# Layer norms of a two-layer decoder: epsilon through the aggregation, two banks and two engines for the turned tiles, bias and key copies after the norm

**Trace summary.** The page is one execution under the profiler, slowest core; times in us unless marked ns, Lnnn a source line. Parts: engine busy times, 40 slices in busy tenths (PEclk is TensorE's granted clock), DMA queues, the critical chain, the costliest instruction groups (busy, mean ns, idle before and its releaser), DMA issues.

```text
span 186.8 us, 3376 instructions; the slowest of 8 cores (184.0 to 186.8 us)
## 1 busy us (share of the span) xinstructions
PE 171.9 (92%) x1211; PEld 122.7 (66%) x1211; DVE 107.3 (57%) x302; ACT 103.3 (55%) x247; POOL 77.3 (41%) x145
## 2 busy tenths in 40 slices
PE   7759999999999889998999879899999999899992
PEld 2336676777664547967999556546565556599992
DVE  2416576666714365566965745499887111476665
ACT  3236586666842455455975544746675863373340
POOL 2303377666653239953930202299930000133340
PEclk9999999999999999999999999999999999999998
DMA  5799998200000000000000240000000000000000
GB/s 102 208 413 365 307 337 284 76 33 0 0 0 4 0 0 0 4 0 0 4 0 2 69 171 4 0 0 0 4 0 0 4 0 0 0 4 0 2 4 28
DMA packets 2564, 11.32 MB, mean 61 GB/s; under 512 B 274, under 2 KB 787, under 8 KB 1780
## 3 DMA queue, kind: packets, MB, share of 16 engines
q1 hardware_dynamic: 2548, 11.11, 18.1%
HBM read 10.98 MB, written 0.13 MB: 59 GB/s over the span
## 4 chain that ended last, share of the span: by engine, by line
PE 68%; DVE 11%; ACT 8%; DMA 5%; POOL 4%; issue 2%; SPq 1%; DVEq 0%
PE PP L235 63%; DMA pack_xw<-in_xw 5%; DVE e_max L1589 3%; POOL a_probs L391 3%; PE PP L510 2%; DVE a_negmax L1261 2%; ACT a_probs L974 2%; PE PP L657 2%; ACT e_probsT L1179 1%; PE PP L459 1%; DVE pack_start L1416 1%; POOL rstd L354 1%; DVE a_probsT L1268 1%; ACT a_qk_high L967 1%; ACT b_probs L1047 1%
## 5 line engine op out<-in xcount | busy, mean ns | idle before, releaser
L354 POOL TENSOR_TENSOR rstd<-var_eps,minus_half 128x2 f32<-128x2 f32 (+1 forms) x7 | 5.3, 752 | 51.3 <-DVE var_eps L1205 45.7
L235 PE MATMUL PP<-ones_for_clock 128*128 128x512 bf16 x95 | 25.1, 401 | 1.3 <-POOL ones_for_clock L376 1.3
L1179 ACT ACTIVATE e_probsT<-PP 128x512 f32<-128x512 f32 x32 | 17.8, 601 | 7.7 <-PE PP L235 7.3
L391 POOL TENSOR_SCALAR a_probs<-a_probs,a_recip 128x256 f32<-128x256 f32 x32 | 14.9, 483 | 13.1 <-DVE a_recip L1273 13.0
L1589 DVE TENSOR_REDUCE e_max<-PP 128x2 f32<-128x1024 f32 x16 | 19.0, 1219 | 1.8 <-PE PP L235 1.6
L974 ACT ACTIVATE a_probs<-PP,a_negmax 128x256 f32<-128x256 f32 x32 | 14.8, 475 | 7.3 <-DVE a_negmax L1261 7.3
L235 PEld LDWEIGHTS PP<-ones_for_clock 128*128 128x128 bf16 x95 | 9.1, 102 | 12.9 <-issue 5.1
L1416 DVE SCALAR_TENSOR_TENSOR pack_start<-PP,router,pack_start 128x128 f32<-128x128 f32 x50 | 14.3, 344 | 5.2 <-PE PP L235 5.0
L235 PEld LDWEIGHTS PP<-e_q_with_max,e_k_stacked 128*128 128x128 f32 x64 | 9.2, 188 | 6.6 <-issue 3.7
L235 PE MATMUL PP<-e_q_with_max,e_k_stacked 128*128 128x256 f32 x64 | 13.0, 309 | 0.2 <-ACT e_probsT L1179 0.2
L444 POOL TENSOR_TENSOR hidden<-silu,up 128x256 f32<-128x256 f32 x9 | 6.7, 740 | 14.7 <-ACT silu L1096 14.7
(11 more groups left out here) (258 smaller groups left out, 435.7 us busy)
## 6 DMA issues: line engine op xcount, KB each, us to landing
c_w<-in_w SPq DMA_DIRECT2D x2, 1024.0 KB, 15.1
pack_fw<-in_fw SPq DMA_DIRECT2D x1, 1104.0 KB, 29.2
f_gate<-in_fg SPq DMA_DIRECT2D x1, 1088.0 KB, 22.0
f_up<-in_fu SPq DMA_DIRECT2D x1, 1088.0 KB, 5.4
pack_cw<-in_cw SPq DMA_DIRECT2D x1, 1028.0 KB, 18.4
pack_ew<-in_ew SPq DMA_DIRECT2D x1, 838.0 KB, 20.5
a_wqk<-in_wqk SPq DMA_DIRECT2D x1, 768.0 KB, 11.8
pack_aw<-in_aw SPq DMA_DIRECT2D x1, 768.0 KB, 13.4
```

The lines of the kernel that those rows point to most:

```text
L235: return mm_(o, l, r, start=first, stop=last)
L391: last = nc.gpsimd.tensor_scalar(PA[h % 4][:, cs], PA[h % 4][:, cs], RECA[:, 2 * h + i:2 * h + i + 1], 1.0, ALU.mult, ALU.mult)
L1179: A(PTE[k][:, 2 * j * N:(2 * j + 2) * N], pb(turned_bank(u)), ACT.Exp, scale=1.0 / math.sqrt(EY)).then_inc(S["e_exp"], 1)
```

**Starting point.**

| | before |
|---|---|
| time, median of 3 runs (lowest, highest) | 188.27 us (188.01, 191.3) |
| the profiled execution's own time | 188.63 us |
| its span on the slowest core, core 3 | 186.8 us |
| spans of the 8 cores | 184.0 to 186.8 us |
| granted TensorE clock of the 8 cores | 0.997 to 1.000 |
| busy: PE / PEld / DVE / ACT / POOL | 92 / 66 / 57 / 55 / 41 % |
| the chain that ended last: PE / DVE / ACT / DMA / POOL | 68 / 11 / 8 / 5 / 4 % |

**Task.**

```python
def _layernorm(x, axis=-1, eps=1e-05):
    m = jnp.mean(x, axis=axis, keepdims=True)
    v = jnp.var(x, axis=axis, keepdims=True)
    return (x - m) / jnp.sqrt(v + eps)

x = x + _L0_attn_ref(_layernorm(x), ...)              # norm a: 16 heads
x = x + _L0_xattn_ref(ctx_768, _layernorm(x), ...)    # norm b, then a second layer norm inside
x = x + _L0_ffn_ref(_layernorm(x), ...)               # norm c: 8 experts
x = x + _L1_attn_ref(_layernorm(x), ...)              # norm d: one head
x = x + _L1_xattn_ref(_layernorm(x), ctx_768, ...)    # norm e: 16 heads, biases, an MLP
x = x + _L1_ffn_ref(_layernorm(x), ...)               # norm f: 16 experts and a shared one
```

**Modification.** The statistics of a tile get a third triple (count 0, mean 0, sum of squares D x eps), written once at the start, so that the aggregation gives var + eps; the separate addition goes, except in norm b, whose two nested norms need another formula. Each aggregation waits for its own tile's statistics alone. The negated mean is made behind a wait for `norm_var`. In norms b, d, e and f the tiles are turned into two banks, ScalarE copies tile 0 and VectorE tile 1. `plus_bias` waits for VectorE's normalised tile. One key copy of ScalarE (`e_high_keys(1)`) goes from before norm c to behind its normalisation. In norm f VectorE first copies tile 0 from PSUM and normalises it from SBUF. The matmuls of ones ahead of the norms become 12 to 11 (b), 3 to 0 (c), 8 to 6 (e) and 12 to 9 (f).

```diff
-        st, mv = sb("bn_parts", 8 * 6), sb("bn_mean_var", 8 * 2)
+        st, mv = sb("bn_parts", 8 * 9), sb("bn_mean_var", 8 * 2)
 # GpSimd
             def plus_bias(layer):
                 k = nth(BIASED, layer)
+                pool.wait_ge(S["norm_xn"], nth(LAYERS, layer))
...
-            inverse_roots(rs[:, 0:NT], vs[:, 0:NT], S["norm_var"], nth(LAYERS, "c"), S["norm_rstd"])
+            inverse_roots(rs[:, 0:NT], mv3[:, 0:NT, 1], S["norm_var"], nth(LAYERS, "c"), S["norm_rstd"])
 # TensorE
-            def front(layer, bank, c0=0):
+            def front(layer, *banks):
                 for i in range(NT):
                     pe.wait_ge(*((S["norm_xn"], nth(LAYERS, layer)), (S["norm_act"], 2 * nth(LAYERS, layer)))[i])
-                    last = turn(pb(bank, c0 + i * P, c0 + (i + 1) * P), xn[:, i * D:(i + 1) * D], ident)
+                    last = turn(pb(banks[i], i * P, (i + 1) * P), xn[:, i * D:(i + 1) * D], ident)
                 last.then_inc(S["norm_xt"], 1)
...
-            keep_clock(3, 12)
-            front("b", 6)
-            pe.wait_ge(S["b_lt"], 1)
+            keep_clock(3, 11)
+            front("b", 6, 4)
+            pe.wait_ge(S["b_lt"], 2)
...
-                keep_clock({"c": 2, "f": 6}[L], {"c": 3, "f": 12}[L])
-                front(L, 7)
-                pe.wait_ge(S["experts_xh"], nth(EXPERTS, L))
+                keep_clock({"c": 2, "f": 6}[L], {"c": 0, "f": 9}[L])
+                front(L, 7, {"c": 7, "f": 5}[L])
+                pe.wait_ge(S["experts_xh"], {"c": 1, "f": 3}[L])
...
-            front("d", 7)
-            pe.wait_ge(S["d_xf"], 1)
+            front("d", 7, 5)
+            pe.wait_ge(S["d_xf"], 2)
...
-            keep_clock(3, 8)
-            front("e", 7)
-            pe.wait_ge(S["e_xf"], 1)
+            keep_clock(3, 6)
+            front("e", 7, 6)
+            pe.wait_ge(S["e_xf"], 2)
 # ScalarE
-            A(LT[:, :], pb(6, 0, N), ACT.Identity, scale=col("xw", "gcol", 2, 3),
+            A(LT[:, 0:P], pb(6, 0, P), ACT.Identity, scale=col("xw", "gcol", 2, 3),
               bias=col("xw", "gcol", 3, 4)).then_inc(S["b_lt"], 1)
...
             def experts(L, inner):
                 normalise(L)
+                if L == "c":
+                    e_high_keys(1)
                 act.wait_ge(S["norm_xt"], nth(LAYERS, L))
-                A(XH[:, :], pb(7, 0, N), ACT.Copy).then_inc(S["experts_xh"], 1)
-                A(XF[:, :], pb(7, 0, N), ACT.Copy).then_inc(S[f"{L}_xf"], 1)
+                n = N if L == "c" else P
+                A(XH[:, 0:n], pb(7, 0, n), ACT.Copy).then_inc(S["experts_xh"], 1)
+                A(XF[:, 0:n], pb(7, 0, n), ACT.Copy).then_inc(S[f"{L}_xf"], 1)
...
             e_high_keys(0)
-            e_high_keys(1)
             experts("c", C_INNER)
...
-            A(XF[:, :], pb(7, 0, N), ACT.Copy).then_inc(S["d_xf"], 1)
+            A(XF[:, 0:P], pb(7, 0, P), ACT.Copy).then_inc(S["d_xf"], 1)
 # (the same for e_xf)
 # VectorE
             def variance(layer):
-                o.wait()
-                for i in range(NT):
-                    last = V.bn_aggr(mv3[:, i, :], st3[:, i, :])
-                o.did(last)
-                o.wait()
-                add_eps(layer).then_inc(S["norm_var"], 1)
+                parts = 6 if layer == "b" else 9
+                o.wait(o.k - 1)
+                o.did(V.bn_aggr(mv3[:, 0, :], st3[:, 0, 0:parts]))
+                o.wait(o.k - 1)
+                last = V.bn_aggr(mv3[:, 1, :], st3[:, 1, 0:parts])
+                if layer == "b":
+                    o.did(last)
+                    o.wait()
+                    last = V.tensor_scalar(vs[:, 0:NT], mv3[:, 0:NT, 1], 1.0 + LN_EPS, LN_EPS * LN_EPS, ALU.mult, ALU.add)
+                last.then_inc(S["norm_var"], 1)
+                dve.wait_ge(S["norm_var"], nth(LAYERS, layer))
                 V.tensor_scalar(negmean[:, 0:1], mv3[:, 1, 0:1], -1.0, None, ALU.mult).then_inc(S["norm_negmean"], 1)
 
             def normalise(layer):
                 if layer == "f":
-                    V.tensor_copy(xt(0), pb(0, 0, D))
+                    o.did(V.tensor_copy(xt(0), pb(0, 0, D)))
+                    o.wait()
                 dve.wait_ge(S["norm_rstd"], nth(LAYERS, layer))
-                V.tensor_scalar(xn[:, 0:D], pb(0, 0, D) if layer == "f" else xt(0), mv3[:, 0, 0:1], rs[:, 0:1], ALU.subtract,
+                V.tensor_scalar(xn[:, 0:D], xt(0), mv3[:, 0, 0:1], rs[:, 0:1], ALU.subtract,
                                 ALU.mult).then_inc(S["norm_xn"], 1)
...
+            V.memset(st3[:, :, 6:8], 0.0)
+            V.memset(st3[:, 0:NT, 8:9], D * LN_EPS)
+            o.did(V.memset(st3[:, NT:NT + MT, 8:9], DC * LN_EPS))
...
+            dve.wait_ge(S["norm_xt"], nth(LAYERS, "b"))
+            V.tensor_scalar(LT[:, P:N], pb(4, P, N), col("xw", "gcol", 2, 3), col("xw", "gcol", 3, 4), ALU.mult,
+                            ALU.add).then_inc(S["b_lt"], 1)
...
+                else:
+                    dve.wait_ge(S["norm_xt"], nth(LAYERS, L))
+                    V.tensor_copy(XH[:, P:N], pb(5, P, N)).then_inc(S["experts_xh"], 1)
+                    V.tensor_copy(XF[:, P:N], pb(5, P, N)).then_inc(S["f_xf"], 1)
+                    dve.wait_ge(S["experts_xh"], 3)
...
             normalise("d")
+            dve.wait_ge(S["norm_xt"], nth(LAYERS, "d"))
+            V.tensor_copy(XF[:, P:N], pb(5, P, N)).then_inc(S["d_xf"], 1)
             e_whole_keys(GY - 1)
...
             normalise("e")
+            dve.wait_ge(S["norm_xt"], nth(LAYERS, "e"))
+            V.tensor_copy(XF[:, P:N], pb(6, P, N)).then_inc(S["e_xf"], 1)
```

More of the change, by code:

```diff
@@ L100, in decoder @@
         XB = sb("x_plus_bias", NT * D)
-        st, mv = sb("bn_parts", 8 * 6), sb("bn_mean_var", 8 * 2)
-        st3 = st[:, :].rearrange("p (t s) -> p t s", s=6)
+        st, mv = sb("bn_parts", 8 * 9), sb("bn_mean_var", 8 * 2)
+        st3 = st[:, :].rearrange("p (t s) -> p t s", s=9)
         mv3 = mv[:, :].rearrange("p (t s) -> p t s", s=2)
@@ L381, in _ @@
             po.wait()
-            inverse_roots(rs[:, 0:NT], vs[:, 0:NT], S["norm_var"], nth(LAYERS, "a"), S["norm_rstd"])
-            inverse_roots(rs[:, NT:NT + MT], vs[:, NT:NT + MT], S["x_var"], 1, S["x_rstd"])
+            inverse_roots(rs[:, 0:NT], mv3[:, 0:NT, 1], S["norm_var"], nth(LAYERS, "a"), S["norm_rstd"])
+            inverse_roots(rs[:, NT:NT + MT], mv3[:, NT:NT + MT, 1], S["x_var"], 1, S["x_rstd"])
             inverse_roots(RR[:, 0:8], SS[:, 0:8], S["x_ss"], 1, S["x_rr"])
@@ L421, in _ @@
             split(FGH, FGL, FGR, "fg_in", "fg_split", 0, STG // 2)
-            inverse_roots(rs[:, 0:NT], vs[:, 0:NT], S["norm_var"], nth(LAYERS, "d"), S["norm_rstd"])
+            inverse_roots(rs[:, 0:NT], mv3[:, 0:NT, 1], S["norm_var"], nth(LAYERS, "d"), S["norm_rstd"])
             plus_bias("d")
-            inverse_roots(rs[:, 0:NT], vs[:, 0:NT], S["norm_var"], nth(LAYERS, "e"), S["norm_rstd"])
+            inverse_roots(rs[:, 0:NT], mv3[:, 0:NT, 1], S["norm_var"], nth(LAYERS, "e"), S["norm_rstd"])
             plus_bias("e")
@@ L434, in _ @@
             split(FUH, FUL, FUR, "fu_in", "fu_split", 0, STG)
-            inverse_roots(rs[:, 0:NT], vs[:, 0:NT], S["norm_var"], nth(LAYERS, "f"), S["norm_rstd"])
+            inverse_roots(rs[:, 0:NT], mv3[:, 0:NT, 1], S["norm_var"], nth(LAYERS, "f"), S["norm_rstd"])
             for q, (n, _) in enumerate(F_INNER):
@@ L584, in _ @@
             pe.wait_ge(loaded["start"], 16)
-            front("a", 7)
+            front("a", 7, 7)
             keep_clock(0, 4)
@@ L699, in route @@
                 def route():
-                    pe.wait_ge(S[f"{L}_xf"], 1)
+                    pe.wait_ge(S[f"{L}_xf"], {"c": 1, "f": 2}[L])
                     for i in range(NT):
@@ L1145, in _ @@
             act.wait_ge(S["norm_xt"], nth(LAYERS, "e"))
-            A(XF[:, :], pb(7, 0, N), ACT.Copy).then_inc(S["e_xf"], 1)
+            A(XF[:, 0:P], pb(7, 0, P), ACT.Copy).then_inc(S["e_xf"], 1)
             act.wait_ge(S["e_kprep"], 1)
@@ L1199, in _, with statistics, variance @@
             o = Own(dve, vector_own)
-            def add_eps(layer):
-                if layer == "b":
[L1204 to L1210, removed]
-                o.wait()
-                for i in range(NT):
-                    last = V.bn_aggr(mv3[:, i, :], st3[:, i, :])
-                o.did(last)
-                o.wait()
-                add_eps(layer).then_inc(S["norm_var"], 1)
+            def statistics(layer, i):
+                o.did(V.bn_stats(st3[:, i, 0:6], pb(i, 0, D) if layer == "f" else xt(i)))
+            def variance(layer):
+                parts = 6 if layer == "b" else 9
[3 more added lines that the diff above has]
+                last = V.bn_aggr(mv3[:, 1, :], st3[:, 1, 0:parts])
+                if layer == "b":
+                    o.did(last)
[3 more added lines that the diff above has]
+                dve.wait_ge(S["norm_var"], nth(LAYERS, layer))
```

(10 more changed lines are left out.)

**Outcome.** New time over old: 0.9881, so faster.

| | before | after |
|---|---|---|
| time, median of 6 runs (lowest, highest) | 188.14 us (187.9, 191.3) | 186.66 us (185.97, 189.09) |
| the profiled execution's own time | 188.63 us | 186.17 us |
| its span on the slowest core | 186.8 us | 184.3 us |
| mean of the 8 cores' spans | 185.19 us | 182.73 us |
| granted TensorE clock of the 8 cores | 0.997 to 1.000 | 0.998 to 1.000 |

The ratio of the times after to before is 0.9881, with a 95% interval of 0.9838 to 0.9923; times 188.14 us that is 185.9 us (185.1 to 186.7). The ratio leaves out the slow executions (191.3 us before, 188.84 and 189.09 us after), which the medians of all six contain.

A forecast was written before the change was run, and what follows sets the result against it. It took TensorE to bound the long stages, but a serial chain over four engines each stage's start; norm gains summed to 2.5 us, taken as 2.4, giving 185.9 us, range 185.1 to 187.2.

The forecast's parts named there:

- what leaves a norm's chain leaves the end: Stage starts: a serial chain over VectorE, GpSimd, ScalarE and TensorE bounds; time taken from it shortens the whole kernel.
- The sum by stages: Norms b to f: gains of b 0.3, c 0.7, d 0.5, e 0.45, f 0.55, together 2.5 us.
- The 0.1 us that it took off: Whole kernel: 2.4 us taken instead of the summed 2.5, as two copies must now be awaited.
- For norm a it forecast nothing: Norm a: no gain, as stage a then waits for weights from a DMA.
- The delayed bias additions: Norms b, d, e: bias addition no longer starts while VectorE normalises (0.47 us median, 0.34 best); up to 0.13 each.
- The halved copy: Norms b, d, e, f: the 0.38 us copy of 256 columns, halved, should lose about 0.1 in each.
- The term that was mis-sized: Norms c, d, e, f: without the separate epsilon addition before GpSimd's power, each gains about 0.25 us.
- a part that the prediction gave to b alone: Norm b, which keeps the epsilon addition: only the earlier aggregation helps, below 0.1 us.
- the key copy and epsilon together: Norm c: moving ScalarE's second key copy (0.60 us) behind the norm, with epsilon, gains about 0.7 us.
- It counted the filling in f only: Norm f: three fewer matmuls of ones give 0.69 us of room, of which the norm can use about 0.45.
- The way to the other side: VectorE's added copies delay d's key sum and f's low part, shorter filling costs TensorE clock; time stays 188.3 us.

**Why the prediction was right, with one term too large and one missing.**

It said 185.9 us, in a range of 185.1 to 187.2, within 2% at 0.85. The median of six runs was 186.66 us, and the ratio 0.9881 (0.9838 to 0.9923) times 188.14 us is 185.9 us. That it meets the forecast to the tenth is luck, as the interval is 0.8 us wide to either side. The main cause of the gain: the norms at the start of stages b to f got shorter by 0.30, 0.72, 0.47, 0.39 and 0.60 us, together 2.48 us out of 17.10, and nothing between them moved by more than 0.04 us. The mean span of the eight cores fell by 2.46 us. A norm got shorter by what was taken out of its chain over the engines (the key copy of c, the addition of epsilon, GpSimd's overlap with VectorE, half of ScalarE's copy), in c and f by that much only because fewer matmuls of ones stood ahead of it too: with their old number put back c, e and f lost 1.25 us again.

- The claim that what leaves a norm's chain leaves the end, since TensorE only fills time there, held: 2.48 us in the norms are 2.46 us in the mean span. The sum by stages (0.3, 0.7, 0.5, 0.45, 0.55) was off by 0.06 us at most in each. The 0.1 us that it took off, as two copies must now be awaited, did not show. For norm a it forecast nothing, and norm b began no earlier after the change (56.52 us in the mean of the cores, 56.43 before).
- The delayed bias additions were to return up to 0.13 us in b, d and e. With their wait taken out, b and d lost 0.13 and e 0.05, and VectorE's normalisation took 0.47 us instead of 0.35. In e ScalarE's tile is the later one, so it needs only part of what VectorE gains. The Trainium skill, SBUF — State Buffer, section "SBUF: two separate sides", calls the port pair that VectorE and GpSimd share an exclusive lock: whichever starts first holds it for the whole instruction and the other fully blocks; for VectorE it names instructions in a two-port mode or, against GpSimd instructions that read SBUF, with two inputs from SBUF. The trace is consistent with this, but no row shows the block or the mode: in d GpSimd's first addition began at 106.11 and took 0.46 us, and VectorE's instruction began at 106.18 and was done at 106.65, 0.08 us after that addition ended, as in b and e; it was 0.12 us late.
- The halved copy was to give about 0.1 us in each of b, d, e and f. With both tiles in one bank again and ScalarE copying them alone, these lost 0.11, 0.10, 0.09 and 0.09. Halving 256 columns took ScalarE from 0.38 to 0.28 us, not to a half.
- The term that was mis-sized is the addition of epsilon, taken out of the chain: "each gains about 0.25" for c, d, e and f, together 1.0. Adding it again by an instruction of its own cost 0.06, 0.20, 0.11 and 0.19 us, together 0.56. In d the power then started 0.46 us after the second aggregation, not 0.27, so 0.19 to 0.20 is all that the instruction took. In c and e less came through, as ScalarE, busy until then with a copy of 512 columns for stage e, becomes the last.
- What made up for it in d is a part that the prediction gave to b alone, each aggregation waiting for its own tile only. From the second tile's statistics to the power (start to start, median of 8 cores) b took 0.84 us before and 0.77 after; d took 0.84 before, 0.77 with epsilon added apart and 0.58 after. So the earlier aggregation brings the power forward by 0.07 us and epsilon by 0.19, together the 0.26 of d. That is about the 0.06 and 0.04 us of b and d that the undone parts leave over; it was not run by itself.
- For c the prediction took 0.7 from the key copy and epsilon together. With the key copy alone put back ahead of the norm, c took 3.57 us, all 0.72 us of its gain gone. So the copy held the norm back by itself, and epsilon without the copy's move would have given nothing there.
- In f VectorE's own copy of tile 0 ahead of its normalisation neither gained nor cost: its tile was ready 0.45 us after the end of the power in both kernels (median of 8 cores). It was not run by itself either.
- What the prediction left out: the three matmuls of ones ahead of norm c. It counted the filling in f only. With the old filling put back c lost 0.64 us, f 0.51 and e 0.09, together 1.25 us, half of the whole gain. In f that is 0.51 where it had said 0.45. In c the forecast of 0.7 came true only because the three were removed too.
- The same edit alone in the kernel before gave 0.26 us, all in f. The two numbers for one edit, 0.26 and 1.25, say what the filling is: a queue behind which the transposes stand. Once the rest of the norm is shorter than the queue, the queue is the norm.
- The way to the other side (VectorE's copies delay its key sum in d and its low part in f, less filling costs clock) did not come: 6.07 us from d's first matmul to the next norm before and after, 24.04 and 24.02 us from f's to the end, a granted clock of 0.998 to 1.000.

The undone parts together cost 1.25 + 0.72 + 0.56 + 0.31 + 0.39 = 3.23 us, more than the 2.48 they gave, because parts guard the same end: in c the key copy or the filling alone gives back 0.72 or 0.64 of 0.72, and in f the filling alone gives back 0.51 of 0.60, to which epsilon (0.19) and the halved copy (0.09) belong as well.

**What to carry to other kernels.**

Where several engines must all be done before the next step, find the two latest, not the one: in norm c of this kernel the key copy (0.72 us), the filling (0.64) and epsilon (0.06) all guarded the same matmul, and their values can't be added. Matmuls that only fill time are work in an ordered queue; when the wait they fill gets shorter, cut them by as much, or up to 0.64 us a place goes back to them. And in a kernel of long, steady stages, measure from a mark in the trace to the next, core by core: these repeated to 0.03 us, where six times of the changed kernel lay between 185.97 and 189.09 us.

**What the runs showed of the hardware that was not expected.**

Cores with the same program leave stage a at quite different times: norm b began between 55.40 and 58.22 us in the kernel before and between 55.47 and 57.57 us after, a spread as large as the whole gain. It goes with the arrival of one pack of weights: after the change ScalarE's first step on it began at 8.83 us on core 1, 9.40 on core 5 and 11.03 on core 7, each time released by the DMA, and norm b at 55.47, 55.94 and 57.57 us. On all eight cores norm b began 46.5 to 46.8 us after that step. Core 1 and core 7:

```profile
8.83 0.77 ACT L991 ACTIVATE b_ctxT<-PP,pack_xw 96x512 f32<-96x512 f32 x1 [1.66 <-DMA pack_xw<-in_xw]
```

```profile
11.03 0.78 ACT L991 ACTIVATE b_ctxT<-PP,pack_xw 96x512 f32<-96x512 f32 x1 [3.82 <-DMA pack_xw<-in_xw]
```

In the run of 191.03 us (the change with the old filling put back) core 1 shows what such a wait can set off. Windows of core 1: us, busy time and number of instructions of PE, PEld, DVE, ACT and POOL, granted clock, DMA share, GB/s.

```profile
8.00:10.00 2.00, 1.23 (x7) 0.60 (x7) 0.00 (x0) 0.00 (x0) 0.00 (x0) 1.00 0.96 278
10.00:12.00 2.00, 1.13 (x4) 0.68 (x4) 0.00 (x0) 0.14 (x1) 0.00 (x0) 1.00 1.02 409
12.00:14.00 2.00, 1.23 (x6) 1.26 (x7) 0.69 (x1) 1.11 (x2) 0.00 (x0) 0.71 1.05 437
14.00:16.00 2.00, 2.00 (x6) 0.91 (x5) 0.56 (x1) 0.60 (x1) 0.00 (x0) 0.50 1.04 415
16.00:18.00 2.00, 2.00 (x14) 1.37 (x13) 0.30 (x2) 0.60 (x1) 1.59 (x1) 0.50 0.99 294
```

TensorE, waiting for weights, was busy for 1.23 and 1.13 of 2 us, and then the granted clock fell, to 0.71 in the mean of 12 to 14 us and to 0.50, the 1.2 GHz level, from 14 to 18 us; this core reached norm b at 61.59 us, where the median of the eight was 56.55. The Trainium skill, TensorE: Matmul & The Clock Gate, section "What's actually happening", puts the clock down to how busy the engine has been lately, with a state of 1.2 GHz and one of 2.4. The rows agree for this core, and core 6 of the same run fell to 0.50 from 14 to 16 us, after 0.47 of 2 us busy from 10 to 12; but core 7 of the changed kernel waited too, with 0.39 of 2 us busy from 10 to 12 us, and kept 1.00, so that such a wait does not bring the drop each time. The drop lies before all the matmuls of ones that were put back, which stand at norm b and later, so it says nothing about them.
